# Four-way tiled score products beside the value products, logits turned by transposes, and a rearranged front in a fused attention and mixture-of-experts kernel

## The diff under test

In every step in which value products run, they are gathered into the second half step of a head, two tiles of keys at a time, and the third and fourth score chunks of the head are each made by four matmuls of 32 queries (`pe_score_chunk_tiled`), issued directly ahead of each group of value products. The logits term of the exp scores is no longer computed a second time: at head 0 the logits in SBUF, which now carry the scale, are transposed into PSUM. `pre_blk` and its loads go. In the front, the parts of batch 0's q and k are formed from PSUM in halves by ScalarE and VectorE, the query scale sits in the weights, the weights come through other queues and in another order, VectorE clears the constant rows of `qz`, and GpSimd norms batch 1. The key selections are spread over the 44 chunks of the lead in halves. Batch 1's K, Q and V projections, batch 0's V projection and block 1's logits move into the first 8 heads of block 0, one task after a half step; batch 1's parts are then formed by GpSimd, and its keys are loaded during blocks 1 and 2. Some short matmuls are added ahead of the front's first ones (`warm_up`). The diff, cut to its core:

```diff
+FRONT_CHUNKS = 4 * LEAD
+HALF_SELECTS = 2 * (HEADS - 2)
+TURN_AT, PRE_AT, EXP_AT, ROWS_AT = (16, 18), (22, 25), 27, 34
...
+    return HALF_SELECTS * n // FRONT_CHUNKS
...
+        def pe_turned_logits(pe, blk, m0):
+            t, b, i = blk
+            if m0 == 0:
+                pe.wait_ge(l_evac, t * 4 + 4)
+            for n in range(4):
+                m, nt = m0 + n // 2, n % 2
+                pe.matmul(s2p[:, m, nt * P:(nt + 1) * P], logits[:, t % 2, nt, m * P:(m + 1) * P], ident[:, :],
+                          is_transpose=True, start=(n == 0), stop=True, skip_group_check=True)
...
+        def pe_score_chunk_tiled(pe, blk, h, c):
+            t, b, i = blk
+            nt, half = c // 2, c % 2
+            pe.wait_ge(ttr_done, t * CHUNKS + (h * 4 + c - 1))
+            for j in range(4):
+                at = nt * P + 32 * j
+                mm = pe.matmul(psum[32 * j:32 * j + 32, S1B + c % 2, :], qz[:, h, at:at + 32],
+                               kd[:, b, h, half * CH:(half + 1) * CH], start=True, stop=True)
+            mm.then_inc(s1_done, 1)
...
+        FIRST_TASKS = (0, 1, 2, 3, 4, 5, 6, 7, 12, 13, 14, 15)
+        def project_half(pe, b, half, bank, w, done):
+            pe.matmul(psum[:, bank, :], w, hT[b][:, half * CH:(half + 1) * CH], start=True,
+                      stop=True).then_inc(done[b], 1)
+        def project_values(pe, b, half):
+            for k in range(4):
+                at = half * CH + k * P
+                mm = pe.matmul(psum[:, MISC, k * P:(k + 1) * P], hT[b][:, at:at + P],
+                               weights[:, 2, :], start=True, stop=True)
+            mm.then_inc(v_mm[b], 1)
+        def pe_first_task(pe, step):
+            half = step % 2
+            if step < 2:
+                if half:
+                    pe.wait_ge(v_out[0], 1)
...
+            elif step < 6:
+                if step == 2:
+                    pe.wait_ge(v_out[0], 2)
+                pe_logits(pe, (1, 0, 1), step - 2)
+            elif step < 8:
+                if half:
+                    pe.wait_ge(k_out1, 1)
+                else:
...
+                    pe.wait_ge(cT_evac, 2)
+                project_half(pe, 1, half, MISC, w_dh[:, 0, :], q_mm)
+            else:
+                if half:
+                    pe.wait_ge(v_out[1], 1)
+                else:
+                    pe.wait_ge(q_out1, 2)
+                project_values(pe, 1, half)
...
+                    if more and (st == 0 or not values):
                         pe_score_chunk(pe, ahead, ah, 2 * st)
...
-                            pe.matmul(s2p[:, m, :], preT[:, b, keys], pre_blk[:, t % 2, :],
-                                      start=(m % 2 == 0), stop=True, skip_group_check=True)
+                        if h == 0 and m % 2 == 0:
+                            pe_turned_logits(pe, blk, m)
                         mm = pe.matmul(s2p[:, m, :], kd[:, b, h, keys], qd[:, h, :],
                                        start=False, stop=True, skip_group_check=True)
                     mm.then_inc(s2_done, 1)
-                    if ahead is blk or not last:
-                        pe_score_chunk(pe, ahead, ah, 2 * st + 1)
-                    if not (first and g == 0):
-                        if step % 8 == 0:
+                    if more and st == 0:
+                        pe_score_chunk(pe, ahead, ah, 1)
+                    elif more and not values:
+                        pe_score_chunk(pe, ahead, ah, 3)
+                    if values and st == 1:
+                        if h % GH == 0:
                             pe.wait_ge(exp_done, t * STEPS + 8 * g)
                             if first and g == 1:
                                 pe.wait_ge(av_zeroed, 1)
                             else:
                                 pe.wait_ge(av_evac, t * GROUPS + (g - 1))
-                        mm = pe_values(pe, b if g else before(blk)[1], (g - 1) % GROUPS, step % 8)
-                        if step % 8 == 7:
+                        for m in range(2 * (h % GH), 2 * (h % GH) + 2):
+                            if more:
+                                pe_score_chunk_tiled(pe, ahead, ah, 2 + m % 2)
+                            mm = pe_values(pe, b if g else before(blk)[1], (g - 1) % GROUPS, m)
...
                         pe.wait_ge(cT_evac, t * 2 + 1)
                         pe_norm(pe, 0)
...
+            pool.wait_ge(ld_qk, 32)
+            pool.tensor_copy(w_dh[:, 1, :].rearrange("p (d h) -> p d h", d=DH),
+                             weights[:, 1, :].rearrange("p (h d) -> p d h", d=DH)).then_inc(w_turned, 1)
+            pool.tensor_scalar(w_dh[:, 0, :].rearrange("p (d h) -> p d h", d=DH),
+                               weights[:, 0, :].rearrange("p (h d) -> p d h", d=DH), float(DH) ** -0.5, None,
+                               ALU.mult).then_inc(w_turned, 1)
...
-                     qd[64:128, :, :].bitcast(F32))
-            for n, rows_n in enumerate(fills):
-                if n:
-                    pool.wait_ge(fills_done, n)
...
+            for w, out_done1 in ((1, k_out1), (0, q_out1)):
+                p = [k_parts1[:, part, :] for part in range(3)] if w else q_parts1
+                pool.wait_ge(out_done1, 2)
+                pool.tensor_copy(p[0], qk1[w]).then_inc(split1[w], 1)
+                pool.wait_ge(split1[w], 1)
+                pool.tensor_tensor(rest1[w], qk1[w], p[0], ALU.subtract).then_inc(split1[w], 1)
+                store_part(w, 0, p[0])
+                pool.wait_ge(split1[w], 2)
+                pool.tensor_copy(p[1], rest1[w]).then_inc(split1[w], 1)
+                pool.wait_ge(split1[w], 3)
+                pool.tensor_tensor(p[2], rest1[w], p[1], ALU.subtract).then_inc(split1[w], 1)
+                store_part(w, 1, p[1])
+                pool.wait_ge(split1[w], 4)
+                store_part(w, 2, p[2])
...
+            def warm_up(times):
+                for n in range(times):
+                    pe.matmul(psum[:, AVB, 0:P], ident_b[:, :], ident_b[:, :], start=True, stop=True)
...
+            pe.wait_ge(ld_w, 96)
+            pe.wait_ge(gate_steps, 1)
             for half in range(2):
...
-                side(h)
-                if h == LEAD - 3:
-                    for j in range(4):
-                        pe_logits(pe, (1, 0, 1), j)
-            for h in range(LEAD + 2, HEADS):
-                select_keys(h)
-            pe.wait_ge(l_evac, 8)
-            pe_max_rows(pe, (0, 0, 0), 0)
-            pe.wait_ge(fills_done, 5)
+                project_half(pe, 0, half, PRE_BANKS[half], weights[:, 3, :], pre_mm)
+            pe.wait_ge(sel_steps, 13)
+            for half in range(2):
+                select_half(0, half)
+            for half in range(2):
+                select_half(1, half)
+            pe_logits(pe, (0, 0, 0), 0, FIRST_L_BANKS[0])
+            for n in range(FRONT_CHUNKS):
+                h, c = n // 4, n % 4
+                if c == 0:
+                    if h < 2:
+                        pe.wait_ge(kd_dve, h + 1)
+                    else:
+                        pe.wait_ge(kd_act, h - 1)
+                pe_score_chunk(pe, (0, 0, 0), h, c)
+                if n < 3:
+                    pe_logits(pe, (0, 0, 0), n + 1, FIRST_L_BANKS[(n + 1) % 2])
+                for i in range(selects_before(n), selects_before(n + 1)):
+                    select_half(2 + i // 2, i % 2)
+                if n in TURN_AT:
+                    if n == TURN_AT[0]:
+                        pe.wait_ge(l_evac, 4)
+                    turn(1, TURN_AT.index(n))
+                if n in PRE_AT:
+                    half = PRE_AT.index(n)
+                    pe.wait_ge(hT_done[1], half + 1)
+                    project_half(pe, 1, half, PRE1_BANKS[half], weights[:, 3, :], pre_mm)
+                if n == ROWS_AT:
+                    pe.wait_ge(pre_out[1], 2)
+                    pe_max_rows(pe, (0, 0, 0), 0)
             pe.wait_ge(kd_act, HEADS - 2)
...
+            def first_part(w, half):
+                banks, mm = (K_BANKS, k_mm) if w else (Q_BANKS, q_mm)
+                act.wait_ge(mm[0], half + 1)
+                act.activation(parts0[w][:, 0, half * CH:(half + 1) * CH], psum[:, banks[half], :],
+                               ACT.Copy).then_inc(cut0[w], 1)
+            def second_part(w, half):
+                cols = slice(half * CH, (half + 1) * CH)
+                act.wait_ge(left0[w], half + 1)
+                act.activation(parts0[w][:, 1, cols], rest[:, w, cols], ACT.Copy).then_inc(cut1[w], 1)
             def keys_out(h):
...
-                    for j in range(4):
-                        act_logits(act, (1, 0, 1), j)
-            for h in range(LEAD + 2, HEADS):
-                keys_out(h)
-            act_max_rows(act, (0, 0, 0), 0, first=True)
+            for n in range(FRONT_CHUNKS):
+                for i in range(selects_before(n), selects_before(n + 1)):
+                    if i % 2:
+                        keys_out(2 + i // 2)
```

(173 more changed lines are left out.)

387 lines of the change are left out of this document (149 added, 238 removed).

## The computation

```python
h = _layernorm(x) * (1 + ca) + sa
pre = silu(h @ Wpre + bpre)
logits = einsum('bnc,bmc->bnm', pre, pre) / sqrt(128)
q, k, v = h @ Wq, h @ Wk, h @ Wv            # 16 heads of 8
score = einsum('bhnd,bhmd->bhnm', q, k) / sqrt(8)
attn = softmax(pi[0] * logits[:, None] + score)   # over 1024 keys
out = einsum('bhnm,bhmd->bhnd', attn, v)
x = x + ga * (reshape(out) @ Wproj + bproj + h)
h = _layernorm(x) * (1 + cb) + sb
x = x + gb * (shared_ffn(h) + routed_experts(h))   # top 1 of 16
```

## Baseline

| what | value |
|---|---|
| measured, median of 3 | 686.09 us (686.05 to 689.24) |
| profiled execution | 685.19 us, span 683.4 us |
| PE / DVE / ACT / POOL busy | 612.0 / 449.5 / 369.4 / 104.1 us |
| stretch from 145 to 495 us: PE busy | 349.9 of 350 us, granted clock 1.00 |
| same stretch: DVE / ACT busy | 274.9 / 223.0 us |
| logits products of block 0, 1, 2, 3 begin at | 128.94, 186.27, 243.73, 301.06 us |
| float32 logits products into the exp scores, 128 records | 37.9 us busy |
| last value products, 64 records back to back | 3.62 us |
| row-maximum chunk on DVE, mean of 512 | 690 ns, one each 0.61 us at the closest |

### Its profile

How to read it: one execution, slowest core, us unless ns; L and a number is a source line. 1 busy time by engine, 2 the same in 40 slices (tenths; PEclk the granted TensorE clock), 3 DMA queues, 4 the chain that set the end, 5 groups by cost and what they waited for, 6 DMA issues and landing times.

```text
span 683.4 us, 11700 instructions
## 1 busy us (share of the span) xinstructions
PE 612.0 (90%) x4489; PEld 292.2 (43%) x4489; DVE 449.5 (66%) x1343; ACT 369.4 (54%) x443; POOL 104.1 (15%) x114
## 2 busy tenths in 40 slices
PE   1699879999999999999999999999999858898980
PEld 1335334444444444444444444444443436346840
DVE  5757529778877867877887786788770386622323
ACT  1446447666665665666566566566578323223420
POOL 8105771100100100000000400000000000450035
PEclk9999989999999999999999999999999985999996
DMA  3151200510421241010010420101007400022323
GB/s 104 23 152 63 78 12 2 89 38 5 61 37 36 39 57 37 2 35 21 17 35 1 115 76 5 37 1 36 25 1 237 133 0 1 24 70 63 107 70 100
DMA packets 44830, 34.93 MB, mean 51 GB/s; under 512 B 4680, under 2 KB 41416, under 8 KB 44680
## 3 DMA queue, kind: packets, MB, share of 16 engines
q1 hardware_dynamic: 36216, 21.77, 11.8%
q0 software_dynamic: 2768, 9.61, 6.5%
q10 hardware_dynamic: 5792, 2.82, 1.5%
HBM read 23.05 MB, written 10.49 MB: 49 GB/s over the span
## 4 chain that ended last, share of the span: by engine, by line
PE 80%; DVE 9%; DMA 3%; ACT 3%; issue 2%; POOL 2%; SPq 0%; POOLq 0%; ACTq 0%; DVEq 0%
PE psum L449 20%; PE psum L369 19%; PE psum L486 16%; PE psum L348 5%; PE psum L484 4%; PE psum L1296 3%; DVE junk L378 3%; PE psum L800 2%; POOL kd L714 2%; PE psum L727 1%; PE psum L457 1%; PE psum L729 1%; PE psum L735 1%; PE psum L1275 1%; DVE work L1525 1%
## 5 line engine op out<-in xcount | busy, mean ns | idle before, releaser
L378 DVE CUSTOM_DVE_ANT_0 junk<-psum,logits 128x512 bf16<-128x512 f32 x512 | 339.6, 690 | 105.6 <-PE psum L369 105.4
L544 ACT ACTIVATE work<-psum 128x1024 f32<-128x1024 f32 x256 | 262.0, 1024 | 129.9 <-PE psum L486 127.2
L369 PE MATMUL psum<-kd,qz 128*128 128x512 bf16 x512 | 194.1, 384 | 3.7 <-DVE row_max L378 1.6
L486 PE MATMUL psum<-qd,kd 128*128 128x256 bf16 x1024 | 162.3, 273 | 0.0
L449 PE MATMUL psum<-work,v_aug 128*9 128x256 f32 x2048 | 157.3, 381 | 0.8 <-ACT av_sb L533 0.8
L486 PEld LDWEIGHTS psum<-qd,kd 128*128 128x128 bf16 x1024 | 98.9, 98 | 49.7 <-issue 15.7
L369 PEld LDWEIGHTS psum<-kd,qz 128*128 128x128 bf16 x512 | 49.6, 97 | 105.7 <-DVE row_max L378 81.9
L449 PEld LDWEIGHTS psum<-work,v_aug 128*9 128x9 f32 x2048 | 31.2, 88 | 78.4 <-issue 75.4
L378 DVE DVE_READ_ACCUMULATOR2_ANT row_max<- 128x1 f32 x512 | 42.2, 82 | 0.0
L348 PE MATMUL psum<-preT,pre_blk 128*128 128x512 f32 x64 | 36.9, 666 | 5.3 <-ACT pre_blk L1459 3.2
L484 PE MATMUL psum<-pre_blk,preT 128*128 128x256 f32 x128 | 37.9, 398 | 3.7 <-DMA qd<-cT 3.7
(11 more groups left out here) (184 smaller groups left out, 488.0 us busy)
## 6 DMA issues: line engine op xcount, KB each, us to landing
qd<-q_parts SPq DMA_DIRECT2D x24, 96.0 KB
sorted_tokens<-zero_rows POOLq DMA_DIRECT2D x8, 256.0 KB, 4.2
kd<-L_ffn_gate_up_proj SPq DMA_DIRECT2D x1, 2048.0 KB, 11.9
kd<-sorted_tokens SPq DMA_DIRECT2D x8, 256.0 KB, 2.8
expert_outputs<-kd ACTq DMA_DIRECT2D x8, 256.0 KB, 2.3
qd<-q_parts SPq DMA_DIRECT2D x24, 64.0 KB
k_parts<-work POOLq DMA_DIRECT2D x6, 256.0 KB, 2.6
kd<-k_parts POOLq DMA_DIRECT2D x6, 256.0 KB, 10.9
```

The source lines that it names most:

```text
L369: pe.matmul(psum[:, S1B + c % 2, :], qz[:, h, nt * P:(nt + 1) * P], kd[:, b, h, half * CH:(half + 1) * CH], start=True, stop=True).then_in ...
L378: dve.tensor_tensor_reduce(out=junk[:, c % 2, :], in0=psum[:, S1B + c % 2, :], in1=logits[:, t % 2, nt, half * CH:(half + 1) * CH], scale= ...
L486: mm = pe.matmul(s2p[:, m, :], kd[:, b, h, keys], qd[:, h, :], start=False, stop=True, skip_group_check=True)
L544: act.activation(probs[:, g % 2, h % GH, 4 * st:4 * st + 4, :], s2p[:, 4 * st:4 * st + 4, :], ACT.Exp).then_inc(exp_done, 1)
```

## Forecast, written ahead of the run

TensorE was taken to set the pace in the blocks, busy 349.9 of 350 us. 686 less 21 (passages), 9 (transposed logits) and 26 (front and block 0), plus 2 (last block), gives 632; with 3 for waits, 635 us, range 617 to 658.

## Measured

Change in run time: -6.0%.

The changed kernel takes 648.06 us in the median (639.77 to 648.71 over four executions) against 687.66 for the kernel before. The ratio is 0.940, with a 95% interval of 0.933 to 0.947. The forecast was 635 us, with a range of 617 to 658.

The account below looks back on a forecast made before the run.

Parts of the forecast that it names:

- Passages between the full array and the tiles: Heads with values and chunks: one passage instead of two, 3.06 to about 2.85 us, about 21 us over some 101 heads.
- Transposed logits: Exp scores: sixteen transposes of about 0.14 us replace eight float32 products of about 0.43; 1.2 us per block, about 9 in all.
- Front and block 0: Row maxima start near 27 us, lead chunks take 0.78, block 0's exp scores start near 63 instead of 93.75; net about 26.
- 3 us for new waits: Allowance for new waits anywhere in the kernel, raising the forecast from 632 to 635 us.
- the prediction's sum without its allowance: Whole kernel: 686 - 21 - 9 - 26 + 2 = 632 us, ahead of the 3 us for new waits.
- The last block: Without chunks in most of its heads, it loses perhaps 2 us to the bunched values.
- The strongest way to end slower: 32-query matmuls do not overlap: tiled chunks cost 0.86 instead of 0.22 us, adding 145, near 780; slower by over 0.5%: 0.04.

## Review

### Why the prediction was right, and where its sum was off

**The main cause.** The kernel got 6% faster for two reasons of about equal size. First, TensorE, which was busy 349.9 of 350 us in the blocks, has less to wait out between its own instructions: with the third and fourth score chunks of each head put back on the full array the kernel took 670.97 us instead of 648.06, so the four-way tiling of these chunks is worth 22.9 us. Second, the front reaches block 0 earlier: its first exp scores began at 64.3 instead of 93.75 us, and 21 to 24 us of this are left once block 0 has done the projections that moved into it. No run took a part of the new front back, so which of its edits earned this isn't shown. The transposed logits add 7 to 9 us. An undisturbed block went from 57.3 to 52.7 us. Two executions of the changed kernel were traced, a short one of 639.77 us and a usual one of 648.18; numbers are of the short one where nothing else is said.

**Passages between the full array and the tiles: right.** The prediction read 0.09 us on the way in and 0.12 on the way out from one step of the old trace, took it that four 32-query matmuls would run side by side as the value products do, and forecast a head of 2.85 us and 21 us in all. The head takes 2.82 us, a tiled chunk 0.22, as much as one on the full array. The Trainium skill, "TensorEngine Tiling (Array Packing)", Key Properties, states that changing the tiling mode drains the engine and that tiles work independently; the trace agrees, with 0.19 to 0.23 us for the way in and out together.

**Transposed logits: mechanism right, size off.** They were put at 0.14 us per transpose, from a row of four in 0.67 us whose length includes the end of the last one; back to back they cost 0.11. That makes head 0 shorter by 1.73 us rather than 1.2. With the logits computed as products again the kernel took 655.13 us, 7 more in the median, and 9.4 more between two traces that both have the long cast told below. That is less than eight times 1.73, because the waits for the query transfer shrank from 6.2 to 2.7 us.

**Both together per block.** The two readings add up to more than the block shows: 16 heads times 0.23, and 1.7, is 5.4 us, while the block is 4.6 shorter. The missing 0.8 us lies in three of its 16 heads. From the block between 323.04 and 375.75 us:

```profile
335.29 0.60 PE L599 MATMUL psum<-qd,kd 128*128 128x256 bf16 x4
336.13 0.40 PE L413 MATMUL psum<-kd,qz 128*32 128x512 bf16 x4 [0.24 <-DVE row_max L423]
...
338.21 0.38 PE L403 MATMUL psum<-kd,qz 128*128 128x512 bf16 x1
338.51 0.28 PE L450 MATMUL psum<-ident_b,c_parts 128*16 128x128 bf16 x2
338.73 0.61 PE L599 MATMUL psum<-qd,kd 128*128 128x256 bf16 x4
```

The tiled chunk waits for VectorE's row maxima here and once more at 361.56, and each time comes 0.3 us later than the 0.53 us behind the exp scores that is usual. The two small matmuls that transpose the row maxima (L450) stand here between work on the full array and add 0.3 us to the head; before the change such a pair followed value products and added 0.1. The prediction's 4.6 (16 times 0.21, and 1.2) met the block by luck: its two terms were too small by about as much as it left out.

**Front and block 0: right in mechanism, 2 to 5 us short.** Forecast were a first row-maximum chunk at 27 us, chunks at 0.78 us each instead of 0.95, block 0's exp scores at 63, and 26 us net after the projections that moved into block 0. The trace has 27.92, 0.80 (the 44th chunk begins at 62.34), 64.3, and 24.2 us at the logits products of block 0. The gain of 29.4 us at the first exp scores is made of 15.8 from the earlier start, 6.7 from the faster chunks and 6.9 from the wait behind them. In the usual execution the net is 21.3: there TensorE's granted clock was 0.50 between 27 and 30 us, after it had stood idle for 3.0 us waiting for the first queries; after nearly the same idle time, 2.9 us, it stayed at 1.00 in the short execution.

**The step that failed: 3 us for new waits.** They were about 13 in the usual execution, and two things make them up; with both mended the kernel took 634.84 us instead of 648.06.

1. *A VectorE cast held by a GpSimd memset, about 7 us.* The change moves batch 1's projections into block 0, so the parts, their stores and the memsets of batch 1's constant rows come 20 us later on GpSimd, beside the row maxima that VectorE takes during block 0 for block 1; a cast of theirs falls into a memset of 6.49 us. In the usual execution the cast lasted 5.40 us instead of 0.20, TensorE idled 5.44 us and then had a granted clock of 0.56 over 5 us; blocks 0 to 1 took 59.6 us instead of 52.9. With these memsets in eight pieces the kernel took 640.74 us instead of 648.06. Before the change the memsets ran from 89.62 to 103.67 us, when VectorE had only row-maximum chunks to do, which kept their 0.69 us. The Trainium skill, "SBUF — State Buffer", Who interferes with whom, states that VectorE and GpSimd share one pair of ports as an exclusive lock, held for the whole instruction, and that casts can need it while reductions do not. The trace agrees: the cast ended within 0.1 us of the memset in two executions, and the reduction 0.03 us ahead of it took its usual 0.19 us.

2. *Zero stores on top of key loads, about 6 us.* The prediction saw that GpSimd's writes of the scaled queries go away, but not that they had also held back the 2 MB of zero stores behind them until block 5. Without them the stores start as block 3 begins, with the last key loads. The query transfer for block 4 takes 18.4 us, against 14.2 with the stores held back, and TensorE waits 4.5 us and then has a granted clock of 0.66 over 5 us. With the stores held back until block 5 and the memsets in pieces, the kernel took 634.84 us, against 640.74 with the memsets in pieces alone.

With both mended, the kernel stands at 634.84 us, where the prediction's sum without its allowance was 632 us. That the two are so close is partly luck: at the logits products of block 0 this kernel is 21.5 us ahead of the old one, where about 26 were forecast, and the last block gained where a loss was forecast.

**The last block: the wrong way.** The bunched values were to cost 2 us there. Its last eleven heads have no chunks, and they run from the first to the second of these rows, before and after the change:

```profile
509.11 0.60 PE L486 MATMUL psum<-qd,kd 128*128 128x256 bf16 x4
...
534.62 1.09 PE L614 MATMUL psum<-ident,kd 128*128 128x128 f32 x8
```
```profile
461.48 1.04 PE L599 MATMUL psum<-qd,kd 128*128 128x256 bf16 x8
...
485.16 1.09 PE L736 MATMUL psum<-ident,kd 128*128 128x128 f32 x8
```

They took 25.5 us and take 23.7, so they gained 1.8 us: with the values in one bunch these heads, too, make the passage once instead of twice. Between them and the last values the short execution then loses 2.0 us, at a granted clock of 0.65 from 488 to 492 us; the usual one loses 0.4 there.

**The strongest way to end slower**, tiled matmuls that do not overlap at 0.86 us a chunk, did not come about.

### What to carry to other kernels

When an instruction stream loses an instruction, look at what stood behind it: its waits also timed everything after it, and a bulk store with nothing else to hold it moves to wherever the stream now runs dry. A long GpSimd memset beside a critical VectorE cast can cost its whole length or nothing, and one trace may not show it; cut it into pieces, and trace more than one execution when their times fall into two groups. Between value products in 32-column tiles, make the neighbouring matmuls tiled too: here it cost nothing, 0.22 us a chunk either way, and saved 0.2 us a head.

### What was not expected of the hardware

- A VectorE cast of 128x16 took 0.40 us in one execution and 5.40 in another of the same kernel. A two-input VectorE operation on the same operands, in block 0 beside GpSimd's splitting of the parts, took 1.81 us instead of 0.23 in the short execution and 1.82 in the usual one.
- After the 5.44 us pause the granted clock was 0.56 over the next 5 us, and the value products took 1.07 us instead of 0.60: a pause of TensorE cost more than its own length, 6.7 us from block to block.
- The query transfer of 192 KB took 14.2 us beside three key loads of 240 KB and 18.4 us with the zero stores as well.
